# Feed-forward jobs regrouped over two pairs of PSUM banks, with new instruction orders, in a one-core transformer block

## The edit

`FFN_JOBS` puts `ffn2(0)` into the first slot in the place of `ffn1(7)`, and `ffn1(7)` into the second slot in the place of `ffn2(0)`. On TensorE `ffn2(0)` now begins ahead of `ffn1(7)`. All five step lists are written anew around that; the steps themselves are the same, with the same number of matmuls, transposes and transfers, but for `WARM_UP`, which goes from 10 to 9. `TURNED` holds the same jobs in another order. The options `DIAG_SUMMED` (off) and `SYNC_PARTS` (4, all parts by SyncE) and their functions are added and leave the instructions as they are. Below are the constants, the list of SyncE, and the start and the last half of that of TensorE; those of GpSimd, ScalarE and VectorE are changed in the same manner and left out.

```diff
--- before.py
+++ after.py
@@ -15,7 +15,7 @@
 P = 128
 LN_EPS = 1e-5
 MASKED = -1e30
-WARM_UP = 10
+WARM_UP = 9
 
 
 
@@ -29,13 +29,15 @@
 
 
 FFN_JOBS = (
-    [(1, 0), (1, 3), (1, 5), (1, 7), (2, 1), (2, 3), (2, 5)],
-    [(1, 1), (1, 4), (1, 6), (2, 0), (2, 2), (2, 4)],
+    [(1, 0), (1, 3), (1, 5), (2, 0), (2, 1), (2, 3), (2, 5)],
+    [(1, 1), (1, 4), (1, 6), (1, 7), (2, 2), (2, 4)],
     [(2, 6)],
     [(1, 2), (2, 7)],
 )
 
-DIAG_LOADED = False
+DIAG_SUMMED = False
+
+SYNC_PARTS = 4
 
 LAST = (2, 7)
 
...
-TURNED = [(1, 4), (1, 5), (1, 6), (1, 7), (2, 0), (2, 1), (3, 3), (3, 4), (2, 2), (2, 3), (3, 5), (2, 4), (3, 6)]
+TURNED = [(1, 4), (1, 5), (1, 6), (1, 7), (2, 0), (3, 3), (2, 1), (3, 4), (2, 2), (3, 5), (2, 3), (3, 6), (2, 4)]
...
             keep_blocks(ffn1(4))
+            load_turned(ffn1(4))
             keep_blocks(ffn1(5))
-            load_turned(ffn1(4))
+            load_turned(ffn1(5))
             keep_values(attn(0))
-            load_turned(ffn1(5))
             load_neighbours(attn(0))
             keep_blocks(ffn1(6))
+            keep_values(attn(1))
+            load_turned(ffn1(6))
+            load_neighbours(attn(1))
             keep_blocks(ffn1(7))
-            load_turned(ffn1(6))
-            keep_values(attn(1))
-            load_turned(ffn1(7))
-            load_neighbours(attn(1))
             keep_values(attn(2))
             load_neighbours(attn(2))
+            load_turned(ffn1(7))
+            keep_blocks(ffn2(0))
+            load_turned(ffn2(0))
             keep_values(attn(3))
-            keep_blocks(ffn2(0))
             load_neighbours(attn(3))
-            load_turned(ffn2(0))
-            keep_blocks(ffn2(1))
             keep_probs(attn(3))
             keep_values(attn(4))
-            load_turned(ffn2(1))
+            keep_blocks(ffn2(1))
             load_probs(attn(3))
             load_neighbours(attn(4))
+            load_turned(ffn2(1))
             keep_probs(attn(4))
+            keep_blocks(ffn2(2))
             keep_values(attn(5))
-            keep_blocks(ffn2(2))
             load_probs(attn(4))
-            keep_blocks(ffn2(3))
             load_turned(ffn2(2))
             load_neighbours(attn(5))
+            keep_probs(attn(5))
             keep_values(attn(6))
+            keep_blocks(ffn2(3))
+            load_probs(attn(5))
+            load_neighbours(attn(6))
             load_turned(ffn2(3))
-            keep_probs(attn(5))
-            load_neighbours(attn(6))
-            load_probs(attn(5))
+            keep_probs(attn(6))
+            keep_blocks(ffn2(4))
+            load_probs(attn(6))
+            load_turned(ffn2(4))
             store(ffn2(0))
             keep_values(attn(7))
-            keep_blocks(ffn2(4))
             store(ffn2(1))
             load_neighbours(attn(7))
-            load_turned(ffn2(4))
-            keep_probs(attn(6))
-            load_probs(attn(6))
+            store(ffn2(3))
             store(ffn2(2))
-            store(ffn2(3))
             store(ffn2(4))
+            store(ffn2(5))
             store(ffn2(6))
-            store(ffn2(5))
             store(ffn2(7))
...
             pe.wait_ge(w0_step, 1)
             layer1_half(ffn1(0), 0)
             layer1_half(ffn1(0), 1)
-            transpose_projections()
             transpose_rows(ffn1(1))
             layer2_first(0)
             layer2_first(1)
+            layer1_half(ffn1(1), 0)
+            layer1_half(ffn1(1), 1)
             layer2_first(2)
-            layer1_half(ffn1(1), 0)
             layer2_first(3)
+            transpose_projections()
             layer2_first(4)
-            layer1_half(ffn1(1), 1)
-            mix_projections()
+            layer2_half(ffn1(1), 0)
             transpose_rows(ffn1(2))
-            layer2_half(ffn1(1), 0)
+            layer2_half(ffn1(1), 1)
             layer1_half(ffn1(2), 0)
             layer1_half(ffn1(2), 1)
             pe.wait_ge(w2_ready, 1)
             layer3(ffn1(0))
+            mix_projections()
             transpose_rows(ffn1(3))
-            layer2_half(ffn1(1), 1)
             layer2_half(ffn1(2), 0)
+            layer2_half(ffn1(2), 1)
             layer1_half(ffn1(3), 0)
             layer1_half(ffn1(3), 1)
-            layer2_half(ffn1(2), 1)
+            layer1_half(ffn1(4), 0)
...
+            scores(attn(4))
+            layer1_half(ffn1(7), 0)
+            transpose_attn_rows(attn(5))
+            layer2_half(ffn2(0), 0)
+            layer1_half(ffn1(7), 1)
+            layer2_half(ffn2(0), 1)
+            attend(attn(3))
+            project_v(attn(5))
             layer2_half(ffn1(7), 0)
-            scores(attn(4))
-            layer1_half(ffn2(0), 1)
+            project_mixed(attn(5))
             layer2_half(ffn1(7), 1)
-            transpose_attn_rows(attn(5))
-            attend(attn(3))
-            layer2_half(ffn2(0), 0)
-            project_v(attn(5))
+            scores(attn(5))
+            transpose_attn_rows(attn(6))
+            layer3(ffn2(0))
+            layer1_half(ffn2(1), 0)
+            attend(attn(4))
+            layer1_half(ffn2(1), 1)
+            project_v(attn(6))
             layer3(ffn1(7))
-            project_mixed(attn(5))
-            layer1_half(ffn2(1), 0)
-            transpose_attn_rows(attn(6))
-            layer1_half(ffn2(1), 1)
-            layer2_half(ffn2(0), 1)
-            scores(attn(5))
-            project_v(attn(6))
-            layer2_half(ffn2(1), 0)
-            attend(attn(4))
-            layer2_half(ffn2(1), 1)
-            layer3(ffn2(0))
             project_mixed(attn(6))
-            transpose_attn_rows(attn(7))
             layer1_half(ffn2(2), 0)
             layer1_half(ffn2(2), 1)
             scores(attn(6))
-            project_v(attn(7))
-            layer1_half(ffn2(3), 0)
-            layer3(ffn2(1))
+            layer2_half(ffn2(1), 0)
+            layer2_half(ffn2(1), 1)
             layer2_half(ffn2(2), 0)
-            layer1_half(ffn2(3), 1)
             attend(attn(5))
             layer2_half(ffn2(2), 1)
+            layer1_half(ffn2(3), 0)
+            transpose_attn_rows(attn(7))
+            layer3(ffn2(1))
+            project_v(attn(7))
+            project_mixed(attn(7))
+            layer1_half(ffn2(3), 1)
+            scores(attn(7))
+            attend(attn(6))
             layer2_half(ffn2(3), 0)
-            project_mixed(attn(7))
             layer2_half(ffn2(3), 1)
             layer3(ffn2(2))
             layer1_half(ffn2(4), 0)
+            transpose_probs(attn(7))
             transpose_rows(ffn2(5))
-            scores(attn(7))
+            transpose_rows(ffn2(6))
+            layer3(ffn2(3))
             layer1_half(ffn2(4), 1)
-            layer3(ffn2(3))
             layer1_half(ffn2(5), 0)
-            attend(attn(6))
+            layer1_half(ffn2(6), 0)
+            layer1_half(ffn2(5), 1)
+            layer1_half(ffn2(6), 1)
+            attend(attn(7))
             layer2_half(ffn2(4), 0)
-            transpose_probs(attn(7))
-            layer1_half(ffn2(5), 1)
             layer2_half(ffn2(4), 1)
-            attend(attn(7))
-            transpose_rows(ffn2(6))
+            layer2_half(ffn2(6), 0)
+            transpose_rows(ffn2(7))
             layer2_half(ffn2(5), 0)
-            layer1_half(ffn2(6), 0)
-            layer1_half(ffn2(6), 1)
-            layer2_half(ffn2(5), 1)
-            layer3(ffn2(4))
-            transpose_rows(ffn2(7))
-            layer2_half(ffn2(6), 0)
             layer1_half(ffn2(7), 0)
             layer1_half(ffn2(7), 1)
             layer2_half(ffn2(6), 1)
+            layer3(ffn2(4))
+            layer2_half(ffn2(5), 1)
             layer2_half(ffn2(7), 0)
             layer2_half(ffn2(7), 1)
+            layer3(ffn2(5))
             layer3(ffn2(6))
-            layer3(ffn2(5))
             layer3(ffn2(7))
```

More of the change, by code:

```diff
@@ L343, in keep_blocks @@
                     sp.wait_ge(blocks_moved[i % TURN_SEMS], 80 * (i // TURN_SEMS))
-                for q in range(Q):
+                for q in range(SYNC_PARTS):
                     part = slice(R * q, R * q + R)
@@ L690, in softmax_exp, with sum_diagonal, keep_late_blocks, keep_late_probs @@
                                          scale=-1.0, accum_out=prob_sum[c][:, i:i + 1]).then_inc(probs_ready[a], 1)
+            def sum_diagonal(job):
+                a, n, c = job[0] - FFN_SLOTS, job[1], attn_copy(job)
+                act.wait_ge(diag_picked, job[2] + 1)
+                for i in range(T):
+                    nc.scalar.activation(diag_terms[a][:, i], diag_block[a][:, i], ACT.Identity,
+                                         accum_out=prob_diag[c][:, i:i + 1]).then_inc(diag_summed, 1)
+            def keep_late_blocks(job):
+                i = turn_number(job)
+                act.wait_ge(turn_done, i + 1)
+                if i >= TURN_SEMS:
+                    act.wait_ge(blocks_moved[i % TURN_SEMS], 80 * (i // TURN_SEMS))
+                for q in range(SYNC_PARTS, Q):
```

(156 more changed lines are left out.)

283 lines of the change are left out of this document (126 added, 157 removed).

## The program it belongs to

```python
x = x + 0.5 * ffn(layernorm(x))          # (8, 256, 128) f32
x = x + attn(layernorm(x))
x = x + 0.5 * ffn(layernorm(x))

def ffn(h):                               # weights are +1 / -1, features 512, 512, 128
    h = relu(s0 * (concat([h, -h]) @ sign(k0))) * 2
    h = relu(s1 * (h @ sign(k1))) * 2
    return s2 * (h @ sign(k2))

def attn(h):                              # one head, causal
    q, k, v = split(h @ W_qkv + b_qkv, 3)
    A = softmax(mask(q @ k.T / sqrt(128)))
    C = w0 * v_prev + w1 * v + w2 * v_next
    return A @ C - diag(A) * (w2 * v_next)
```

## The kernel as it stood

| what | value |
|---|---|
| median of 3 runs | 120.22 us (119.84 to 120.36) |
| time of the profiled execution | 120.76 us |
| span of its trace | 119.0 us |
| TensorE matmul busy | 114.3 us (96%), 1088 instructions |
| TensorE weight load busy | 100.7 us (85%) |
| VectorE busy | 94.6 us (80%) |
| ScalarE busy | 78.0 us (66%) |
| GpSimd busy | 78.5 us (66%) |
| granted TensorE clock, mean | 1.0 |
| chain that ended last | PE 77%, SyncE's queue 7%, DMA 5%, VectorE 4% |

### Its profile

How to read it: one execution, slowest core, us unless ns; L and a number is a source line. 1 busy time by engine, 2 the same in 40 slices (tenths; PEclk the granted TensorE clock), 3 DMA queues, 4 the chain that set the end, 5 groups by cost and what they waited for, 6 DMA issues and landing times.

```text
span 119.0 us, 3094 instructions
## 1 busy us (share of the span) xinstructions
PE 114.3 (96%) x1088; PEld 100.7 (85%) x1088; DVE 94.6 (80%) x312; ACT 78.0 (66%) x193; POOL 78.5 (66%) x168
## 2 busy tenths in 40 slices
PE   6999899999999999999999999999899999999991
PEld 2459789898998999889989999999789999898890
DVE  1969999977697999888899799698595895956762
ACT  4168677769689786996569586686365666745420
POOL 4189445563889998899798899889969945400000
PEclk9999999999999999999999999999999999999999
DMA  2891010243345302552463445757563110001004
GB/s 83 237 240 17 0 50 24 44 88 95 89 82 142 94 0 73 136 143 37 65 163 97 72 91 137 207 107 201 133 131 82 49 45 0 6 10 40 0 0 132
DMA packets 25863, 10.24 MB, mean 86 GB/s; under 512 B 13160, under 2 KB 25720, under 8 KB 25848
## 3 DMA queue, kind: packets, MB, share of 16 engines
q1 hardware_dynamic: 25848, 10.05, 34.9%
HBM read 5.97 MB, written 4.07 MB: 84 GB/s over the span
## 4 chain that ended last, share of the span: by engine, by line
PE 77%; SPq 7%; DMA 5%; DVE 4%; issue 2%; ACT 1%; DVEq 0%
PE ps_ffn L1282 15%; PE ps_ffn L1281 15%; PE ps_attn L1364 5%; PE ps_attn L1282 4%; PE ps_attn L1281 4%; PE ps_attn L1358 4%; PE ps_ffn L1293 4%; PE ps_ffn L1294 4%; DMA prob_t<-turned_probs 4%; PE ps_ffn L1248 3%; PE ps_ffn L1247 3%; SPq L352 3%; PE ps_attn L1340 2%; PE ps_attn L1332 2%; PE ps_attn L1323 2%
## 5 line engine op out<-in xcount | busy, mean ns | idle before, releaser
L1282 PE MATMUL ps_ffn<-h_lo,w 128*128 128x256 f16 x192 | 43.2, 273 | 0.0
L1281 PE MATMUL ps_ffn<-h_hi,w 128*128 128x256 f16 x192 | 43.2, 272 | 0.0
L1282 PEld LDWEIGHTS ps_ffn<-h_lo,w 128*128 128x128 f16 x192 | 18.8, 98 | 2.6
L1281 PEld LDWEIGHTS ps_ffn<-h_hi,w 128*128 128x128 f16 x192 | 18.8, 98 | 2.2
L654 ACT ACTIVATE h_hi<-ps_ffn 128x512 f16<-128x512 f32 x24 | 14.2, 593 | 8.4 <-PE ps_ffn L1282 8.4
L648 ACT ACTIVATE h_hi<-ps_ffn 128x512 f16<-128x512 f32 x26 | 15.2, 598 | 5.9 <-PE ps_ffn L1248 5.7
L936 DVE SCALAR_TENSOR_TENSOR h_lo<-ps_ffn,h_hi 128x512 f16<-128x512 f32 x26 | 17.4, 680 | 1.5 <-ACT h_hi L648 1.4
L943 DVE SCALAR_TENSOR_TENSOR h_lo<-ps_ffn,h_hi 128x512 f16<-128x512 f32 x24 | 15.9, 673 | 1.4 <-ACT h_hi L654 1.4
L512 POOL TENSOR_TENSOR ln_rstd<-ln_var,neg_half 128x2 f32<-128x2 f32 x20 | 14.0, 700 | 1.7
L1294 PE MATMUL ps_ffn<-w,h_lo 128*128 128x128 f16 x104 | 13.0, 219 | 0.0
L1293 PE MATMUL ps_ffn<-w,h_hi 128*128 128x128 f16 x104 | 13.0, 219 | 0.0
(11 more groups left out here) (125 smaller groups left out, 282.0 us busy)
## 6 DMA issues: line engine op xcount, KB each, us to landing
turned_blocks<-turned SPq DMA_DIRECT2D x36, 32.0 KB, 1.6
xt_rows<-turned_blocks SPq DMA_DIRECT2D x9, 128.0 KB, 2.3
neighbours<-v_rows SPq DMA_DIRECT2D x8, 128.0 KB, 2.1
v_above<-neighbours SPq DMA_DIRECT2D x8, 128.0 KB, 2.2
v_below<-neighbours SPq DMA_DIRECT2D x8, 128.0 KB, 2.3
out_y<-x_sb SPq DMA_DIRECT2D x7, 128.0 KB, 1.8
turned_probs<-prob_turned SPq DMA_DIRECT2D x16, 48.0 KB, 2.1
prob_t<-turned_probs SPq DMA_DIRECT2D x4, 192.0 KB, 2.6
```

What stands on the lines that cost most here:

```text
L1281: nc.tensor.matmul(dst, w, h1_hi[c][:, j], start=(j == 0), stop=False)
L1282: last = nc.tensor.matmul(dst, w, h1_lo[c][:, j], start=False, stop=(j == FB - 1))
```

## Forecast, written ahead of the run

TensorE was taken to bound the kernel nearly everywhere, 114.3 of 119.0 us. From 120.2 us, less 0.2 for the start, less 0.8 for old waits, plus about 0.4 for new ones: 119.6 us, range 118.7 to 120.9 us.

## Measured

Change in run time: +1.3%.

The changed kernel takes 122.04 us (median of 19 executions, 121.01 to 124.09) against 120.31 us before (119.7 to 121.19, 19 executions): ratio 1.013, 95% interval 1.0102 to 1.0158. It is slower, and above the top of the predicted range.

A forecast was written before the change was run, and what follows sets the result against it.

The forecast's parts named there:

- New orders can only win back waits, 0.8 us at most: TensorE between first and last matmul: matmul count same but one of zeros, so only waits can be won, 0.8 us at most.
- The 0.4 us at 14 us: TensorE's wait for the last low half at 14 us, 0.4 us, one of two waits of note in the trace before.
- The wait for probabilities: TensorE's 0.4 us wait for the probabilities of attention job 5, the other wait of note in the trace before.
- One matmul of zeros fewer gives 0.2 us: TensorE's start: one more of six matmuls behind the transposes runs at the slow pace, so gain about 0.2, not 0.44 us.
- One or two waits of 0.2 to 0.5 us stay or appear, 0.4 us in all: Round trips of probabilities, with less work between scores and attend: one or two such waits, about 0.4 us added.
- the two transfer times, 2.08 and 4.31 us: Round trip of probabilities through DRAM: 2.08 us out and 4.31 us back, behind the queue's other issues.
- The prediction's count of work for job 6, "about 15.7 us" before: Estimated work between scores and attend of job 6, shrinking from about 15.7 us to 11.2 us.
- The strongest way to the other side is 121.2 us, loads of jobs 3 and 5 late behind another job's blocks: Probabilities of jobs 3 and 5 each about 1 us late, attend stalls TensorE 2 us in all, 121.2 us; slower: 0.19.

## Afterwards

### Why the prediction was wrong

**The main cause.** The new orders put SyncE's single in-order list on the path that sets the end: around the probabilities of attention jobs 4 and 5, and, less surely for the ordinary execution, at the round trip of `ffn1(4)`. It issues every transfer of the DRAM round trips, and holds all that follow while it waits for one. With the eight value-row stores issued by ScalarE's queue and the tap-row load moved behind the first two round trips, all compute lists as changed but for those eight issues, the loss fell from a ratio of 1.013 (1.0102 to 1.0158) to 1.003 (0.9996 to 1.0064); the intervals do not meet. Either edit alone left 1.0114 and 1.0105, each with an interval that meets that of the changed kernel, so how the loss divides between the two is not shown. The value rows stored by ScalarE's queue in the kernel before changed nothing (1.0012, 0.9992 to 1.0031), so that relief helps only where the list is full; moving the tap load in the kernel before was not tried. The traces agree: after the change the turned probabilities of job 4 waited 0.87 us for SyncE to reach them, before it 0.02 us. And moving the loads of the probabilities of jobs 4 and 5 forward within that list made it worse, 125.87 us, with the wait for probabilities down from 1.4 to 0.2 us and 2.6 us of waits for turned feed-forward rows new: the list is full, and a place given to one item is taken from another. A loss of 0.3% is left with both edits, with an interval that includes none; the trace of that run has stops of 0.67 us, for a load of turned rows that took 4.2 us to land, and of 0.57 us, for a step of ScalarE, and no run takes them out.

**"New orders can only win back waits, 0.8 us at most."** As a bound on the gain it was sound, but the whole of it was then put into the sum. The 0.4 us at 14 us went and came back as about 0.5 us in two smaller stops, one at 8.45 us and one at 24.55 us. The wait for probabilities did not go; it became 1.74 us over jobs 4 and 5. The old trace also flattered the sum: its span was 119.0 us, where the median span before is 118.3 us, so a typical execution had less to win back than I read from it.

**"One matmul of zeros fewer gives 0.2 us."** The two traces show 0.59 us at the first layer-one matmul, 7.75 to 7.16 us, but this pair can't size the gain. The moment at which the pace doubles moves from execution to execution: with ten such matmuls that first matmul began at 7.75, 7.10 and 6.73 us in three traces, and with nine between 6.58 and 7.16 us in eight. Ten in the changed kernel took 122.62 us with an interval that overlaps that of nine, so neither 0.2 us nor nothing is ruled out. It was also the wrong place to count, as an earlier start did not reach the middle. The run that began at 6.58 us had its attention job 0 under way no sooner than the changed kernel's trace: layer three of `ffn1(1)`, just ahead of it, began at 24.69 us against 24.55 us. The chain there runs through VectorE's list, SyncE and the round trip of `ffn1(4)`, and not through TensorE's start. The Trainium skill, "TensorE: Matmul & The Clock Gate", section "What's actually happening", says that the number of cold matmuls varies between runs of one kernel; the traces agree that the warm-up varies, with six matmuls of zeros in 1.91 us before, and in 1.75 and 1.40 us after.

**"One or two waits of 0.2 to 0.5 us stay or appear, 0.4 us in all."** This is the step that failed. In the changed kernel's trace the waits are 0.76 us ahead of job 4's attend step and 0.98 us ahead of job 5's, and with three smaller ones they come to 2.43 us. I had counted the matmul work between scores and attend for jobs 5 and 6 and compared it with the two transfer times, 2.08 and 4.31 us, and had not added up what SyncE's list puts ahead of the store and between the two transfers. For job 5 the time from the first part's issue to the load's went from 4.05 us (75.43 to 79.48) to 5.99 us (71.37 to 77.36), as the load now stands behind another job's blocks. The load landed slowly in both kernels, after 4.31 and 4.58 us, so the landing is hardly part of the difference, though at 2.5 us, as in other runs, there would have been no stop (an estimate from the 79.9 us of such a landing and TensorE free at 81.1 us). For job 4 it is not the time between store and load, which was 6.35 us before, with no stop, and 6.04 us after. There the first part went out 4.56 us after the scores had started instead of 3.40 us, 0.87 us of it behind the queue, and the attend step came 12.55 us after them, the stop not counted, instead of 12.99 us. The prediction's count of work for job 6, "about 15.7 us" before, is also too high: between the end of its scores and its attend step the trace has about 14.3 us beside the stop of job 5. Job 6, whose cover I saw shrink most, had no such stop in the changed kernel's trace.

**"The strongest way to the other side is 121.2 us, loads of jobs 3 and 5 late behind another job's blocks."** The mechanism was the right one for job 5: its load was issued at 77.36 us, behind blocks that waited for VectorE until 75.50 us. Job 3 was wrong and job 4 was missed. The way to the other side was given less than one chance in five, 0.19 for any slower outcome, and the outcome lay 0.8 us beyond even its time.

**What the prediction did not look at.** The round trip of `ffn1(4)`. Its first reader moved from 31.63 us to 23.58 us, eight microseconds sooner, while its blocks are ready only at 14.8 us, and SyncE cannot issue them before it has waited for the tap lines. The tap load was issued at 14.23, 14.91, 15.08, 15.71, 16.79 and 16.85 us in six traces of the changed lists, and the stop ahead of that reader was 0, 0, 0, 0.40, 1.69 and 2.25 us. In the last two the granted clock then stood at 0.50 for about 3 us, which doubled the step of the matmuls, 0.107 us against 0.055 us for 128 columns. With the tap load moved alone the median was 121.26 us, 0.8 us under the changed kernel. That this stop is part of the ordinary loss is not shown by those medians, whose intervals overlap, and the two large stops are in executions of 124.6 and 126.34 us, well above the median of their run. It is borne out by one comparison: with the value rows already stored by ScalarE's queue, moving the tap load too brought the ratio from 1.0114 (1.0074 to 1.0155) to 1.003 (0.9996 to 1.0064). In the changed kernel's own trace there was no stop ahead of the reader, and one of 0.31 us just behind it, at 24.55 us, at the end of a chain that runs through this round trip.

Putting the reader back on TensorE alone did not help (122.29 us). ScalarE's list had been changed too, and sat 1.33 us idle for the same rows ahead of steps that attention job 0 needs. So where a reader stands on one engine is not the cause by itself; the round trip moved forward in several lists together. No run moved it back in all of them.

### What to carry to other kernels

When the matmul work stays the same and fills the span, a new order can win only the waits in the trace, and can lose more than that: here 0.8 us were to be won and 1.7 us were lost. So price it by the longest chain each moved item hangs on, the queue included: count the issues ahead of a store and between it and the load that reads it back, with the waits of each and the time to land. A test that moves one item in a full in-order list measures the list and not the item; take issues out of the list, run the same edit on the old kernel as a control, and make both suspected edits together as well as apart before dividing the loss between them. And compare the profiled execution's span with the median first, since a stop in one trace may be a matter of that execution.

### What the runs showed of the hardware

A stop of TensorE of about 2 us was followed by about 3 us at a granted clock of 0.50, which began about a microsecond after the stop had ended (25.77 us, then 0.83 from 26 to 27 us and 0.50 from 27 us); a stop of 1.69 us in another run was followed by the same, and stops of 0.98 and 1.51 us in other runs were followed by none. TensorE had no matmul in flight for about 2 us, and was back at work when the clock fell to its lower level of 1.2 GHz. The loss from such a stop is thus larger than the stop.

A store of three columns of 128 single floats (`tap_lines`) took 6.6 us from its issue to the issue that waited for it in the trace of the changed kernel (7.59 to 14.23 us) and 8.59 us in another. The Trainium skill, "DMA: Bandwidth & Descriptors", section "Rules for kernel authors", says that a non-contiguous last dimension becomes one descriptor per element, and the long duration for 1.5 KB, beside 1.6 us for 32 KB of `turned_blocks`, fits that; no run stores the same bytes in another form.

Loads that SyncE issues close behind each other landed late here. In the changed kernel's trace the 192 KB of job 5's probabilities and three loads of 128 KB were issued within 1.4 us, from 77.36 to 78.77 us, and landed after 4.6, 2.4, 4.5 and 4.4 us. The same 192 KB, issued at 76.10 and at 78.11 us in two other runs with small stores behind it in place of those loads, landed after 2.5 us. With the tap load moved the same four loads in the same order took 2.8 us for the probabilities and over 4 us for two of the others, so which of them is late differs between executions. That they hold each other up is inferred from this and was not isolated.
